# Split q and k in PSUM with TensorE subtractions, take statistics by batch, and add the expert results on TensorE

**Profile.** How to read it: one execution, slowest core, us unless ns; L and a number is a source line. 1 busy time by engine, 2 the same in 40 slices (tenths; PEclk the granted TensorE clock), 3 DMA queues, 4 the chain that set the end, 5 groups by cost and what they waited for, 6 DMA issues and landing times. The chain is left out here.

```text
span 637.3 us, 15145 instructions
## 1 busy us (share of the span) xinstructions
PE 552.9 (87%) x4019; PEld 354.9 (56%) x4063; DVE 486.4 (76%) x1532; ACT 397.1 (62%) x742; POOL 309.7 (49%) x532
## 2 busy tenths in 40 slices
PE   5685899999999898999998877899999999999910
PEld 3452444443444344444433744788888888888810
DVE  8997988988888888888863887887666666666627
ACT  3671677767777676766677787455555555555534
POOL 3000634656656474534455001666777777667310
PEclk9985999999999999999999989999999999999965
DMA  7284386434333442313212640111111111111159
GB/s 215 89 265 143 122 268 198 150 101 139 116 119 115 132 135 80 117 52 120 84 56 70 164 132 10 39 47 46 43 50 45 41 45 49 42 45 48 33 153 255
DMA packets 69656, 66.48 MB, mean 104 GB/s; under 512 B 9176, under 2 KB 58856, under 8 KB 69592
## 3 DMA queue, kind: packets, MB, share of 16 engines
q1 hardware_dynamic: 64320, 55.86, 28.6%
q0 software_dynamic: 4576, 9.38, 5.2%
q10 hardware_dynamic: 712, 0.66, 0.3%
HBM read 35.55 MB, written 30.18 MB: 103 GB/s over the span
## 5 line engine op out<-in xcount | busy, mean ns | idle before, releaser
L550 DVE CUSTOM_DVE_ANT_0 b_unused<-b_max_ps,above 128x512 bf16<-128x512 f32 (+2 forms) x384 | 182.1, 510 | 28.7 <-PE b_max_ps L608 18.9
L725 ACT ACTIVATE b_probs<-b_ab_ps 128x1024 f32<-128x1024 f32 x128 | 130.5, 1021 | 64.7 <-PE b_ab_ps L632 64.4
L772 POOL TENSOR_SCALAR_AFFINE_SELECT b_probs<-b_probs 128x256 f32<-128x256 f32 (+1 forms) x320 | 106.7, 361 | 110.1 <-ACT b_probs L725 102.1
L608 PE MATMUL b_max_ps<-k_own,q_pack 128*128 128x384 bf16 (+3 forms) x493 | 119.2, 306 | 15.9 <-DVE b_row_max L550 8.7
L608 PEld LDWEIGHTS b_max_ps<-k_own,q_pack 128*128 128x128 bf16 x512 | 42.7, 98 | 107.2 <-DVE b_row_max L550 83.5
L662 PE MATMUL b_o_ps<-b_probs,v_aug 128*32 128x512 f32 (+3 forms) x1024 | 94.8, 444 | 1.3 <-POOL b_probs L772 0.8
L1351 POOL DMA_INDIRECT y_rows<-d_y,dst x71 | 70.2, 989 | 47.2 <-DVE d_y L1527 40.4
L1513 DVE TENSOR_TENSOR d_g<-d_silu,d_ps 128x512 f32<-128x512 f32 x71 | 48.8, 688 | 42.3 <-ACT d_silu L1458 26.2
L1345 POOL DMA_INDIRECT h_ring<-h_rows,src x70 | 68.9, 984 | 22.6 <-issue 18.3
L632 PE MATMUL b_ab_ps<-q_pack,k_own 128*128 128x128 bf16 (+2 forms) x360 | 71.2, 303 | 7.2 <-DVE b_row_max L550 5.0
L1464 ACT ACTIVATE d_g_hi<-d_ps 128x512 fp32r<-128x512 f32 x71 | 42.5, 598 | 39.5 <-PE d_ps L1396 39.5
(11 more groups left out here) (229 smaller groups left out, 991.5 us busy)
## 6 DMA issues: line engine op xcount, KB each, us to landing
sums<-out_T SPq DMA_DIRECT2D x32, 256.0 KB, 2.1
q_pack<-q_rows SPq DMA_DIRECT2D x64, 98.0 KB
k_rows<-pieces SPq DMA_DIRECT2D x24, 256.0 KB, 3.1
q_rows<-pieces SPq DMA_DIRECT2D x24, 256.0 KB, 3.2
k_own<-k_rows SPq DMA_DIRECT2D x64, 96.0 KB
b_raw<-in_w_T SPq DMA_DIRECT2D x16, 256.0 KB, 3.7
scratch<-sums SPq DMA_DIRECT2D x9, 256.0 KB, 3.4
x<-in_x SPq DMA_DIRECT2D x4, 512.0 KB, 4.7
```

Source lines behind the costliest of these rows:

```text
L550: last = nc.vector.tensor_tensor_reduce(unused[:, at, c:c + n], max_ps[at][:, c:c + n], above[:, L - n:L], 1.0, -LOWEST, ALU.add, ALU.max, ...
L608: last = nc.tensor.matmul(bank[:, c:c + 128 * (i + 1)], q_pack[:, gv, j // 2, i * 128:(i + 1) * 128], k_own[:, gv, j, 0:128 * (i + 1)], st ...
L725: nc.scalar.activation(probs[:, g % 2, j // 2, 1024 * (j % 2):1024 * (j % 2 + 1)], ab_ps[:, 1024 * (j % 2):1024 * (j % 2 + 1)], ACT.Exp, s ...
L772: nc.gpsimd.affine_select(out=p, in_=p, pattern=pattern, compare_op=ALU.is_ge, fill=0.0, base=0, channel_multiplier=-1).then_inc(masked, 1)
```

**Starting point.**

| what | value |
|---|---|
| median of 3 runs | 639.5 us (638.82 to 640.78) |
| profiled execution | 639.21 us, of which 637.3 us span |
| busy share of the span | TensorE 87%, VectorE 76%, ScalarE 62%, GpSimd 49% |
| 30 to 40 us | TensorE 7.29, VectorE 9.76, ScalarE 6.44 of 10 us busy, granted clock 0.83 |
| 40 to 50 us | TensorE 7.54, VectorE 8.73, ScalarE 9.92 of 10 us busy, granted clock 1.00 |
| 50 to 60 us | TensorE 5.57, VectorE 8.21, ScalarE 0.44 of 10 us busy, granted clock 0.52 |
| 616 to 624 us | TensorE 0, VectorE 4.43, ScalarE 5.24 of 8 us busy, DMA 291 GB/s |
| 624 to 637 us | TensorE 0, VectorE 10.29, ScalarE 4.97 of 13 us busy, DMA 254 GB/s |

**Reference program.**

```python
mod = (_silu(c) @ wmod).reshape(8, 6, 1, -1)
sa, ca, ga, sb, cb, gb = (mod[:, i] for i in range(6))
ga = (2 * (ga >= 0) - 1) * jnp.maximum(jnp.abs(ga), 0.25)      # gb likewise
h = _layernorm(x) * (1 + ca) + sa
x = x + ga * attn(h, W_qkv, b_qkv, W_out, b_out)               # causal, 16 heads of 8 channels
h = _layernorm(x) * (1 + cb) + sb
x = x + gb * ffn(h, gate_w, w1, w2, w3)                        # top 2 of 8 experts
# ffn, for each expert e:
#   h = silu(x @ w1[e].T) * (x @ w3[e].T);  out += wte[:, e:e+1] * (h @ w2[e].T)
```

**Change tried.** In the first stage `rest` is gone. TensorE multiplies the piece that was written by a negative identity (`minus`) and accumulates onto k or q where they lie in PSUM; `mid` and `lo` are then both read from PSUM with the bias added. This puts four bf16 matmuls of 128x512 for each batch on TensorE, and lets the next projection into a buffer wait for `lo`, not for `rest`. The loop of TensorE over batches is written out in a new order. Layer-norm statistics are taken for four tiles at a time instead of eight, and all of VectorE's work has a new order, with the two gate clamps between the last batches instead of before the third. In the last stage TensorE adds the two expert results of a batch by two fp32 matmuls with the identity, after 30 bf16 matmuls without use for the result; VectorE reads the sum from PSUM when it applies the gate.

```diff
-        rest, wqk, wqk_done = sb("rest", [128, 2, 2, L]), sb("wqk", [128, 2, D]), sem("wqk_done")
+        wqk, wqk_done = sb("wqk", [128, 2, D]), sem("wqk_done")
+        minus, minus_set = sb("minus", [128, 128], BF16), sem("minus_set")
         x = keep["x1"]
         norm = sb("norm", [128, 2, TB, D])
-        stats = sb("stats", [128, 2 * TB, 6])
+        stats = sb("stats", [128, TB, 6])
...
+            nc.scalar.activation(minus[:], ident[:], ACT.Copy, scale=-1.0).then_inc(minus_set, 1)
             for b in range(NB):
                 par, cols = b % 2, slice(b * L, (b + 1) * L)
                 for which, (done, acc) in enumerate(((k_done, k_ps), (q_done, q_ps))):
                     act.wait_ge(done, b + 1)
                     nc.scalar.activation(hi[which][:, cols], acc[par][:], ACT.Identity,
                                          bias=bias_qk[:, 1 - which:2 - which]).then_inc(hi_done, 1)
-                if b in (1, 3):
-                    square_root(b // 2 + 2)
-                if b + 2 < NB:
-                    modulate(b + 2)
                 act.wait_ge(v_done, b + 1)
                 nc.scalar.activation(v_all[:, TB * b:TB * (b + 1), :].rearrange("p t c -> p (t c)"), v_ps[par][:],
                                      ACT.Copy).then_inc(v_copied, 1)
-                for which in range(2):
-                    act.wait_ge(rest_done, 2 * b + which + 1)
-                    nc.scalar.activation(mid[which][:, cols], rest[:, par, which, :], ACT.Copy).then_inc(mid_done, 1)
+                if b + 2 < NB:
+                    modulate(b + 2)
+                for which, acc in enumerate((k_ps, q_ps)):
+                    act.wait_ge(less_hi, 2 * b + which + 1)
+                    nc.scalar.activation(mid[which][:, cols], acc[par][:], ACT.Identity,
+                                         bias=bias_qk[:, 1 - which:2 - which]).then_inc(mid_done, 1)
+                if b in (0, 2):
+                    square_root(b // 2 + 2)
 
...
-            def statistics(i):
-
-                tiles = slice(2 * TB * i, 2 * TB * (i + 1))
-                dve.wait_ge(x_in[min(i, 2)], 16 if i < 2 else 32)
-                if i:
-                    dve.wait_ge(aggr_done, i)
-                for t in range(2 * TB):
-                    last = nc.vector.bn_stats(stats[:, t, :], x[:, 2 * TB * i + t, :])
+            def statistics(b):
+
+                tiles = slice(TB * b, TB * (b + 1))
+                dve.wait_ge(x_in[min(b // 2, 2)], 16 if b < 4 else 32)
+                if b:
+                    dve.wait_ge(aggr_done, b)
+                for t in range(TB):
+                    last = nc.vector.bn_stats(stats[:, t, :], x[:, TB * b + t, :])
                 last.then_inc(stats_done, 1)
-                dve.wait_ge(stats_done, i + 1)
-                for t in range(2 * TB):
-                    last = nc.vector.bn_aggr(mean_var[:, 2 * TB * i + t, :], stats[:, t, :])
+                dve.wait_ge(stats_done, b + 1)
+                for t in range(TB):
+                    last = nc.vector.bn_aggr(mean_var[:, TB * b + t, :], stats[:, t, :])
                 last.then_inc(aggr_done, 1)
-                dve.wait_ge(aggr_done, i + 1)
-                nc.vector.tensor_scalar(var[:, tiles], mean_var[:, tiles, 1], EPS, None, ALU.add).then_inc(var_done, 1)
+                dve.wait_ge(aggr_done, b + 1)
+                last = nc.vector.tensor_scalar(var[:, tiles], mean_var[:, tiles, 1], EPS, None, ALU.add)
+                if b % 2:
+                    last.then_inc(var_done, 1)
 
...
-            def batch(b):
-                par, cols = b % 2, slice(b * L, (b + 1) * L)
-                if b >= 2:
-                    dve.wait_ge(lo_done, 2 * b - 2)
+            def low_parts(b):
                 for which, acc in enumerate((k_ps, q_ps)):
-                    dve.wait_ge(hi_done, 2 * b + which + 1)
-                    nc.vector.scalar_tensor_tensor(rest[:, par, which, :], acc[par][:], bias_qk[:, 1 - which:2 - which],
-                                                   hi[which][:, cols], ALU.add, ALU.subtract).then_inc(rest_done, 1)
-
-            def low_parts(b):
-                for which in range(2):
-                    dve.wait_ge(mid_done, 2 * b + which + 1)
-                    nc.vector.tensor_tensor(lo[which][:, b * L:(b + 1) * L], rest[:, b % 2, which, :],
-                                            mid[which][:, b * L:(b + 1) * L], ALU.subtract).then_inc(lo_done, 1)
+                    dve.wait_ge(less_mid, 2 * b + which + 1)
+                    nc.vector.tensor_scalar(lo[which][:, b * L:(b + 1) * L], acc[b % 2][:], bias_qk[:, 1 - which:2 - which], None,
+                                            ALU.add).then_inc(lo_done, 1)
 
             nc.vector.memset(keep["k_own"][:].rearrange("p g j n -> p (g j n)").bitcast(F32), 0.0).then_inc(rows_set, 1)
             statistics(0)
+            statistics(1)
             inverse_root(0)
             normalize(0)
             dve.wait_ge(mod_done, 1)
@@ -274,23 +272,33 @@
             step(nc.vector.tensor_scalar(mod[:, CA, :], mod[:, CA, :], 1.0, None, ALU.add))
             nc.vector.engine_nop().then_inc(mod_copied, 1)
             normalize(1)
-            statistics(1)
+            statistics(2)
+            statistics(3)
+            dve.wait_ge(w_in, 48)
+            inverse_root(1)
+            normalize(2)
+            normalize(3)
+            statistics(4)
+            statistics(5)
+            low_parts(0)
+            inverse_root(2)
+            normalize(4)
+            statistics(6)
+            low_parts(1)
+            normalize(5)
+            statistics(7)
+            low_parts(2)
+            inverse_root(3)
+            normalize(6)
+            low_parts(3)
+            normalize(7)
+            low_parts(4)
             step(nc.vector.tensor_scalar(mod[:, CB, :], mod[:, CB, :], 1.0, None, ALU.add))
             clamp_gate(nc, dve, step, mod[:, GA, :], sign[:], mag[:])
+            low_parts(5)
             clamp_gate(nc, dve, step, mod[:, GB, :], sign[:], mag[:])
-            dve.wait_ge(w_in, 48)
-            inverse_root(1)
-            for b in range(NB):
-                if b + 2 < NB:
-                    normalize(b + 2)
-                batch(b)
-                if b in (0, 2):
-                    statistics(b // 2 + 2)
-                if b in (1, 3):
-                    inverse_root(b // 2 + 2)
-                if b:
-                    low_parts(b - 1)
-            low_parts(NB - 1)
+            low_parts(6)
+            low_parts(7)
...
-            def transpose_batch(b, par, first):
+            def transpose_batch(b):
                 pe.wait_ge(norm_done, b + 1)
-                if not first:
+                if b >= 2:
                     pe.wait_ge(hT_done, b - 1)
                 for t in range(TB):
-                    last = nc.tensor.transpose(trans_ps[par][:, t * 128:(t + 1) * 128],
-                                               norm[:, par, t, :], ident[:])
+                    last = nc.tensor.transpose(trans_ps[b % 2][:, t * 128:(t + 1) * 128], norm[:, b % 2, t, :], ident[:])
                 last.then_inc(trans_done, 1)
 
-            def project_batch(b, par, first):
+            def project_batch(b):
+                par = b % 2
                 pe.wait_ge(hT_done, b + 1)
-                if not first:
-                    pe.wait_ge(rest_done, b * 2 - 2)
+                if b >= 2:
+                    pe.wait_ge(lo_done, 2 * b - 3)
+                nc.tensor.matmul(k_ps[par][:], wqk[:, 1, :], hT[:, par, :], start=True, stop=True).then_inc(k_done, 1)
+                if b >= 2:
+                    pe.wait_ge(lo_done, 2 * b - 2)
+                nc.tensor.matmul(q_ps[par][:], wqk[:, 0, :], hT[:, par, :], start=True, stop=True).then_inc(q_done, 1)
+                if b >= 2:
                     pe.wait_ge(v_copied, b - 1)
-                nc.tensor.matmul(k_ps[par][:], wqk[:, 1, :], hT[:, par, :], start=True, stop=True).then_inc(k_done, 1)
-                nc.tensor.matmul(q_ps[par][:], wqk[:, 0, :], hT[:, par, :], start=True, stop=True).then_inc(q_done, 1)
                 for t in range(TB):
                     last = nc.tensor.matmul(v_ps[par][:, t * D:(t + 1) * D], hT[:, par, t * 128:(t + 1) * 128],
                                             wqkv[:, 2 * D:3 * D], start=True, stop=True)
                 last.then_inc(v_done, 1)
 
-            transpose_batch(0, 0, True)
-            transpose_batch(1, 1, True)
+            def take_off(b, part, written, done):
+
+                for which, acc in enumerate((k_ps, q_ps)):
+                    pe.wait_ge(written, 2 * b + which + 1)
+                    nc.tensor.matmul(acc[b % 2][:], minus[:], part[which][:, b * L:(b + 1) * L], start=False, stop=True,
+                                     skip_group_check=True).then_inc(done, 1)
+
+            transpose_batch(0)
+            transpose_batch(1)
             pe.wait_ge(wqk_done, 1)
```

(58 more changed lines are left out.)

**Effect.** The edit hardly moved the run time (-0.39%).

The kernel takes 636.81 us (median of 8 runs, 635.39 to 638.42) where the kernel before took 638.77 us beside it: a ratio of 0.9961, 95% interval 0.9949 to 0.9974, or about 2.5 us less (1.7 to 3.3 us). Differences in us are worked out from the ratio throughout; the two medians themselves lie 2.0 us apart here. One execution, of the run with VectorE's order alone, took 911.15 us at a mean granted clock of 0.56 (0.96 in the others of that run) and is left out of its ratio. The profiled execution took 636.63 us, of which 634.9 us are span (639.21 and 637.3 before).

What follows compares the result with a forecast made beforehand. VectorE was taken to bound the first stage, with TensorE and ScalarE setting the pace after the change. Attention 1.5 us earlier and 0.9 us saved in the tail sum to -2.4 us: 637.1 us, range 634.5 to 640.5.

Steps and rivals of the forecast that it cites:

- VectorE was the limit of the first stage, and taking the remainder from it hands the stage to TensorE: First stage: VectorE, 9.76 of 10 us busy, loses 1.4 us for each batch; TensorE and ScalarE then set the pace.
- A batch takes 4.0 to 4.4 us: First stage, TensorE: projections 2.61 us, transposes about 0.6, four subtractions up to 1.2, against a mean of about 4.35 before.
- the upper bound of 1.2 us: First stage, TensorE: four subtractions for each batch at 0.31 us at most, up to 1.2 us together.
- ScalarE's round: First stage: ScalarE's round, 3.54 us where it doesn't wait, was to stay near 3.7 us.
- TensorE's clock need not fall in the middle of the stage: First stage: with less on VectorE's path, TensorE's clock need not fall at 33 us; no separate size given.
- Attention starts 1.5 us earlier: End of first stage: attention's first matmul, at 52.88 us before, comes 1.5 us earlier.
- the end behind it, which was feared to grow by two subtractions: End of first stage: lo now ends behind two subtractions in a row, counted against the gain; no separate size given.
- What the first stage wins at its end reaches the end of the kernel: Whole kernel: attention's 1.5 us earlier start counts in full in the sum of -2.4 us.
- The tail gives 0.9 us because one addition leaves VectorE: Behind the last scaling at 630.4: one fp32 matmul (0.9), gate, two residuals at 0.6 each; end about 633.4, was 634.3.
- The way to the other side, a tail 10 us longer because the clock falls: Tail: 30 matmuls don't hold the clock, additions take 3.4 us a batch, about 648 us; chance of slower 0.14.

**Why the prediction was right, and where two of its steps missed.**

Forecast was 637.1 us, 2.4 us less, with 1.5 us from the first stage and 0.9 us from the tail. Measured were 636.81 us and, by the ratio to the kernel before beside it, 2.5 us less (1.7 to 3.3). Both parts contribute: with the first stage changed alone the kernel took 637.82 against 639.34 us (1.3 us less, interval 0.6 to 2.0), with the tail changed alone 638.38 us (1.15 us less, 0.5 to 1.8). These two together are the cause of the outcome: in both stretches VectorE worked almost without a gap, and a pass of its was given to TensorE. In the first stage neither the split in PSUM alone (ratio 0.9998, 0.9987 to 1.0008) nor VectorE's new order alone (1.0004, 0.9992 to 1.0016) made the kernel faster; it takes both.

- **VectorE was the limit of the first stage, and taking the remainder from it hands the stage to TensorE: right.** From 30 to 40 us VectorE fell from 9.76 to 7.00 us busy and TensorE rose from 7.29 to 9.67. With the order of VectorE changed alone and the remainder left on it, it stayed at 9.72 us busy and the kernel was no faster.
- **A batch takes 4.0 to 4.4 us: right**, 4.07 us from projection to projection, 39.80 to 43.87. The four subtractions cost less than the upper bound of 1.2 us: 1.03 us from first start to last end. ScalarE's round was put near 3.7 us and was 4.00, in step with TensorE's 4.07.
- **TensorE's clock need not fall in the middle of the stage: right, but not what made it faster.** Before, it waited 2.71 us for a normalized batch and then took 1.92 us for a projection at half clock at 34.7 us; afterwards the granted clock is 1.00 from 30 to 40 us, and was 0.83. With VectorE's order changed alone the clock was 1.00 there too, and attention started 0.83 us later. What the step left out is the clock at the start of the stage. With TensorE as the limit, a clock that comes back late there moves everything behind it: in three profiled executions of the new first stage the first projection took 1.60 to 1.63 us and attention started at 50.28 to 50.31 us, in a fourth it took 1.91 us, the next one 1.64 (1.02 in the others), and attention started at 51.17. With the old first stage three executions differed as much at their first projections (1.65 to 1.91 us for the first, 1.02 to 1.91 us for the next), and the second batch's projection started at 18.94 to 18.96 us in all of them.
- **Attention starts 1.5 us earlier: undersized in three traces of four.** It starts 2.57 us earlier in the kernel after, 50.31 for 52.88, and 1.5 to 1.7 us earlier in the execution with the late clock. The last k projection came 1.17 us earlier (45.04 to 43.87), and the end behind it, which was feared to grow by two subtractions, shrank from 7.13 to 6.11 us, since VectorE, with neither remainder nor backlog, ends its last low parts at 49.98 and not 52.17; the barrier gives 0.38 more.
- **What the first stage wins at its end reaches the end of the kernel: not borne out by the times.** With the first stage alone 2.60 us of earlier start in its trace went with 1.3 us less (0.6 to 2.0). With the split in PSUM alone attention started 1.21 us earlier and the time did not move. So the forecast of 1.5 us for this stage lies near the measured 1.3 partly by luck, as a start undersized by 1.1 us meets a loss of 1.3 us that was left out. One place was looked at, a wait of attention's DMA queue for stores, 2.1 us where it was 1.0. With that wait one unit later the kernel took 637.83 us, or 1.5 us less than before (0.8 to 2.0), so it is not shown to be the place. The traces show no loss up to the experts, which start 1.8 to 3.4 us earlier in the four executions with the new first stage than in the three with the old. But three of these four are among the fastest three of their kernel, two of the three others are among its slower ones, and the experts' unchanged code alone took 212.3 to 214.4 us, more of a difference than the missing piece. A late clock at the start of the stage accounts for up to 0.9 us of it in an execution; how often it comes late in the unprofiled ones, and what takes the rest, stays open.
- **The tail gives 0.9 us because one addition leaves VectorE: right in mechanism, and about right in size.** Before, VectorE ran three passes of 0.6 us for each batch, without a gap from 621.6 us on, while the loads came every 1.8 us, and ended 3.87 us behind the last scaling. Now it is 3.20 us, and 3.17 with the tail alone: 0.7 us in the traces, where the forecast had 0.9, and 1.15 us in the kernel's time (0.5 to 1.8).
- **The way to the other side, a tail 10 us longer because the clock falls: it didn't happen, and would not have cost so much.** With the 30 matmuls without use ahead of the additions every addition took 1.02 to 1.13 us. Without them TensorE idled 7.31 us, ran two additions at half clock (2.07 and 1.91 us), and was back at full clock during the third; the kernel took 637.79 us against 639.3 before, still 1.5 us less. What was wrong in that rival is that all eight batches would be slow. The clock came back in the third addition, and from there 1.72 us of work for a batch that arrives every 1.8 us slowly makes up the delay. The price was some 0.5 us at the end of this trace, and about 1 us by the ratios (0.9976 against 0.9961), which the overlap of their intervals doesn't show to be more than noise.

The price of reading from PSUM on VectorE can be read too: two `lo` passes took 1.28 us from SBUF (a subtraction of two tensors) and take 1.41 us from PSUM (a scalar addition). The Trainium skill, VectorE: DVE Perf Modes, "Why PSUM operands drop a tier", has fp32 operands from PSUM at the basic rate only, for want of a second read port; the trace agrees in that the simpler operation is not faster. VectorE still gains, as the pass that made the remainder, 1.4 us for a batch, is gone.

**What to carry to other kernels.**

When an engine is 98% busy in a stage, move one of its passes to an engine that has room and reorder what is left: here moving the pass alone brought no time that could be measured, the order alone none either, both together 1.3 us. Judge a stage by many executions of the whole kernel, not by where the next stage starts in one trace: the same first stage ended 0.9 us later in one of four traces, and 2.6 us won at its end in one trace went with 1.3 us in the time. In the last stage VectorE ran without a gap and ended behind the last load, and taking one pass of 0.69 us for each batch from it saved 0.7 us at the end of the trace. A matmul with the identity can do that work if TensorE's time for a batch, 1.72 us here, is shorter than the time between loads, 1.8 us.

**What was unexpected of the hardware.**

TensorE, at 1.2 GHz after 7.31 us without work, came back to 2.4 GHz during the third fp32 addition, between 617.5 and 618.7 us, with continuous work from 613.91 on. The identity additions then ran every 0.86 us. At the start of the first stage the return from 1.2 to 2.4 GHz came at different times in executions of the same code, during the first projection in three and not before the second in a fourth, with TensorE busy from about 12 us on in all four. Where TensorE was the limit of the stage, that moved the next stage by 0.86 us (50.31 to 51.17); where VectorE was, the second batch's projection started at 18.94 to 18.96 us whatever the clock had done.
